# The last layer's routed loop written out two tiles ahead, and its results read back in longer runs

### What does this kernel compute?

```python
xt = x.reshape(-1, embed_dim)
logits = xt @ w_gate
top_logits, sel = jax.lax.top_k(logits, TOP_K)          # TOP_K = 2
probs = jax.nn.softmax(top_logits, axis=-1).astype(x.dtype)
h = jax.nn.silu(jnp.einsum('td,edh->eth', xt, w1)) * jnp.einsum('td,edh->eth', xt, w3)   # 256 hidden values
y = jnp.einsum('eth,ehd->etd', h, w2)
yk = y[sel.T, t_idx[None, :], :]
out = jnp.einsum('ktd,tk->td', yk, probs)
...
x = x + _L3_attn_ref(xn, L3_attn_W) + _L3_ffn_ref(xn, L3_ffn_w_gate, L3_ffn_w1, L3_ffn_w3, L3_ffn_w2)
```

### What does the change do?

In the last layer the loop over 13 turns becomes 39 tiles written out on every engine. TensorE does a tile's first products two tiles ahead of its second product, and turns a tile over four ahead; VectorE fetches the weights four ahead. There are four buffers for loaded tiles instead of three; the fetches of three tiles past the last, which the loop needed, are gone. For b3 the tokens' places in yg are renumbered, so that a partition's four rows of a lot stand side by side in yg; a lot is read by one transfer with both choices (2 KB runs) instead of two (512 byte runs), and VectorE adds the choices of lot i + 1 before it adds lot i to x. The same numbering is used by the layer before it, which reads its own table in the same manner. Semaphore counts that the loop needed at the start are gone. The diff, cut to its core:

```diff
-        steps("b3_dve", [f"{w}{i}" for i in range(NT) for w in "sx"])
+        steps("b3_dve", ["s0"] + [n for i in range(NT) for n in ([f"s{i + 1}"] * (i + 1 < NT) + [f"x{i}"])])
...
-        got3 = GOT[3].rearrange("p (k a d) -> p k a d", k=2, d=P)
+        got3 = GOT[3].rearrange("p (k n) -> p k n", k=2)
 
         def b3_sync(eng):
 
             for k in range(3):
-                eng.wait_ge(s[f"x3_stored{k}"].sem, 16 * TURNS[3])
-            rows = yg[3].rearrange("(k a p) d -> k p a d", k=2, p=P)
+                eng.wait_ge(x3_stored[k], 16 * (M3 // 3))
+            rows = yg[3].rearrange("(k i p a) d -> i p k (a d)", k=2, i=NT, p=P)
             for i in range(NT):
-                for k in range(2):
-                    eng.dma_start(got3[:, k, 4 * i:4 * i + 4, :], rows[k, :, 4 * i:4 * i + 4, :])\
-                       .then_inc(back3[i], 16)
+                eng.dma_start(got3[:, :, i * T:(i + 1) * T], rows[i]).then_inc(back3[i], 16)
...
-            def result(i):
+            def both(i):
+                eng.wait_ge(back3[i], 16)
+                lot = GOT[3][:, i * T:(i + 1) * T]
+                eng.tensor_tensor(lot, lot, GOT[3][:, N + i * T:N + (i + 1) * T], ALU.add).then_inc(st.sem, 1)
+
+            both(0)
+            for i in range(NT):
+                if i + 1 < NT:
+                    both(i + 1)
                 eng.wait_ge(pe.sem, pe.at(f"t{i}"))
                 eng.tensor_tensor(tile(x, i), tile(x, i), bank(i), ALU.add).then_inc(st.sem, 1)
-
-            for i in range(NT):
-                eng.wait_ge(back3[i], 32)
-                lot = GOT[3][:, i * T:(i + 1) * T]
-                eng.tensor_tensor(lot, lot, GOT[3][:, N + i * T:N + (i + 1) * T], ALU.add).then_inc(st.sem, 1)
-                result(i)
...
-                3: [work[:, 18560 + k * 130:18560 + (k + 1) * 130] for k in range(3)]}
+                3: [work[:, a:a + 130] for a in (18560, 18690, 18820, 19456)]}
...
-                 3: [work[:, 18960 + k * 2:18962 + k * 2] for k in range(3)]}
+                 3: [work[:, 18960 + k * 2:18962 + k * 2] for k in range(4)]}
         x_to = {2: [wb[:, 5444 + k:5445 + k].bitcast(U32) for k in range(3)],
-                3: [work[:, 18966 + k:18967 + k].bitcast(U32) for k in range(3)]}
-        T_BANK, Y_BANK = [0, 6, 7], [4, 5, 4]
-        steps("x3_pe", ["g0", "g1", "y0", "g2", "y1", "y2"], TURNS[3], base=1)
-        steps("x3_turned", ["t0", "t1", "t2"], TURNS[3] + 1, base=1)
-        steps("x3_act", ["a0", "a1", "a2"], TURNS[3], base=1)
-        steps("x3_ready", ["r0", "r1", "r2"], TURNS[3] + 1, base=1)
-        steps("x3_dve", ["h0", "h1", "y0", "h2", "y1", "y2"], TURNS[3], base=1)
-        for k in range(3):
-            steps(f"x3_loaded{k}", ["l"], base=1)
-            steps(f"x3_stored{k}", ["l"])
+                3: [work[:, 18968 + k:18969 + k].bitcast(U32) for k in range(3)]}
+        G3_BANK, T_BANK, Y_BANK = [1, 2, 3], [0, 6, 7], [4, 5]
+        M3 = NTILES[3]
+        steps("x3_turned", [f"t{m}" for m in range(M3)])
+        steps("x3_ready", [f"r{m}" for m in range(M3)])
+        steps("x3_pe", ["g0", "g1"] + [n for m in range(M3) for n in ([f"g{m + 2}"] * (m + 2 < M3) + [f"y{m}"])])
+        steps("x3_act", [f"a{m}" for m in range(M3)])
+        steps("x3_dve", ["h0", "h1"] + [n for m in range(M3) for n in ([f"h{m + 2}"] * (m + 2 < M3) + [f"y{m}"])])
+        x3_loaded = [sem(f"x3_loaded{k}") for k in range(4)]
+        x3_stored = [sem(f"x3_stored{k}") for k in range(3)]
...
         def x3_sync(eng):
             rd = s["x3_ready"]
-
-            def load(t, k):
-                eng.dma_start(x_in[3][k], xg[3][bass.ds(t * P, P), :]).then_inc(s[f"x3_loaded{k}"].sem, 16)
-
             eng.wait_ge(scattered[3], 16 * NTOK * CH[3])
-            for k in range(3):
-                load(k, k)
-            for k in range(3):
-                eng.wait_ge(rd.sem, rd.at(f"r{k}"))
-                load(3 + k, k)
-            with eng.Fori(0, TURNS[3] - 1) as i:
-                for k in range(3):
-                    eng.wait_ge(rd.sem, rd.at(f"r{k}", i + 1))
-                    load(i * 3 + 6 + k, k)
+            for m in range(M3):
+                if m >= 4:
+                    eng.wait_ge(rd.sem, rd.at(f"r{m - 4}"))
+                eng.dma_start(x_in[3][m % 4], xg[3][m * P:(m + 1) * P, :]).then_inc(x3_loaded[m % 4], 16)
...
         def x3_pe(eng):
             st, tn, rd, dv = [s[f"x3_{n}"] for n in ("pe", "turned", "ready", "dve")]
 
-            def turn(k, j):
-
-                eng.wait_ge(s[f"x3_loaded{k}"].sem, j * 16 + 17)
-                eng.transpose(ps[:, T_BANK[k], 0:P], x_in[3][k][:, 0:P], ident).then_inc(tn.sem, 1)
-
-            def first(k, i):
-                eng.wait_ge(rd.sem, rd.at(f"r{k}", i))
+            def turn(m):
+
+                eng.wait_ge(x3_loaded[m % 4], 16 * (m // 4 + 1))
+                eng.transpose(ps[:, T_BANK[m % 3], 0:P], x_in[3][m % 4][:, 0:P], ident).then_inc(tn.sem, 1)
+
+            def first(m):
+
+                eng.wait_ge(rd.sem, rd.at(f"r{m}"))
                 for n in range(4):
-                    mm = eng.matmul(ps[:, 1 + k, n * P:(n + 1) * P], x_w[3][k][:, n * P:(n + 1) * P], x_T[3][k],
-                                    start=True, stop=True)
+                    mm = eng.matmul(ps[:, G3_BANK[m % 3], n * P:(n + 1) * P], x_w[3][m % 3][:, n * P:(n + 1) * P],
+                                    x_T[3][m % 3], start=True, stop=True)
                 mm.then_inc(st.sem, 1)
 
-            def second(k, i, at):
-                eng.wait_ge(dv.sem, dv.at(f"h{k}", i))
-
-                eng.wait_ge(dv.sem, dv.at("y0", i) if k == 2 else i * dv.per + dv.base)
+            def second(m, at):
+
+                eng.wait_ge(dv.sem, dv.at(f"h{m}"))
+                if m >= 2:
+                    eng.wait_ge(dv.sem, dv.at(f"y{m - 2}"))
                 for n in range(HID3 // P):
-                    mm = eng.matmul(ps[:, Y_BANK[k], 0:P], x_h[3][k][:, n * P:(n + 1) * P],
+                    mm = eng.matmul(ps[:, Y_BANK[m % 2], 0:P], x_h[3][m % 3][:, n * P:(n + 1) * P],
                                     wa[:, bass.ds(at + 512 + n * P, P)], start=(n == 0), stop=(n == HID3 // P - 1))
                 mm.then_inc(st.sem, 1)
 
-            for k in range(3):
-                turn(k, 0)
-            with eng.Fori(0, TURNS[3]) as i:
-                first(0, i)
-                first(1, i)
-                at = [weights_at(3, e) for e in experts_of(eng, i)]
-                second(0, i, at[0])
-                turn(0, i + 1)
-                first(2, i)
-                second(1, i, at[1])
-                turn(1, i + 1)
-                turn(2, i + 1)
-                second(2, i, at[2])
+            for m in range(3):
+                turn(m)
+            first(0)
+            turn(3)
+            first(1)
+            for m in range(M3):
+                if m % 3 == 0:
+                    at = [weights_at(3, e) for e in experts_of(eng, m // 3)]
+                if m + 2 < M3:
+                    first(m + 2)
+                second(m, at[m % 3])
+                if m + 4 < M3:
+                    turn(m + 4)
 
         def x3_act(eng):
             st, pe = s["x3_act"], s["x3_pe"]
             eng.preload_act_table(ACT.Silu)
-            with eng.Fori(0, TURNS[3]) as i:
-                for k in range(3):
-                    eng.wait_ge(pe.sem, pe.at(f"g{k}", i))
-                    eng.activation(x_sg[k], ps[:, 1 + k, 0:2 * P], ACT.Silu).then_inc(st.sem, 1)
+            for m in range(M3):
+                eng.wait_ge(pe.sem, pe.at(f"g{m}"))
+                eng.activation(x_sg[m % 3], ps[:, G3_BANK[m % 3], 0:2 * P], ACT.Silu).then_inc(st.sem, 1)
 
...
-            def fetch(k, j, e, last=None):
-
-                eng.wait_ge(tn.sem, tn.at(f"t{k}", j))
+            def fetch(m, e):
+
+                k = m % 3
+                eng.wait_ge(tn.sem, tn.at(f"t{m}"))
                 eng.tensor_copy(x_w[3][k], wa[:, bass.ds(weights_at(3, e), 512)])
-                if last is not None:
-                    eng.wait_ge(st.sem, st.at(f"y{k}", last))
-                eng.tensor_copy(x_row[3][k], x_in[3][k][:, P:P + 2])
+                if m >= 4:
+                    eng.wait_ge(st.sem, st.at(f"y{m - 4}"))
+                eng.tensor_copy(x_row[3][m % 4], x_in[3][m % 4][:, P:P + 2])
                 eng.tensor_copy(x_T[3][k], ps[:, T_BANK[k], 0:P]).then_inc(rd.sem, 1)
 
-            def hidden(k, i):
-                eng.wait_ge(ac.sem, ac.at(f"a{k}", i))
-                eng.tensor_tensor(x_h[3][k][:, 0:2 * P], x_sg[k], ps[:, 1 + k, 2 * P:4 * P], ALU.mult)\
+            def hidden(m):
+
+                k = m % 3
+                eng.wait_ge(ac.sem, ac.at(f"a{m}"))
+                eng.tensor_tensor(x_h[3][k][:, 0:2 * P], x_sg[k], ps[:, G3_BANK[k], 2 * P:4 * P], ALU.mult)\
                    .then_inc(st.sem, 1)
 
-            def result(k, i):
-
-                if not isinstance(i, int):
```

(79 more changed lines are left out.)

### What does the profiler show before the change?

One profiled execution on the slowest core, in us unless ns is written; L12 is line 12 of the kernel. 1 busy time (PEld: TensorE's weight loads), 2 busy tenths in 40 slices (PEclk: granted clock), 3 DMA queues, 4 the chain that ended last, 5 costly groups with the idle time before them and its releaser, 6 DMA issues.

```text
span 852.8 us, 13078 instructions
## 1 busy us (share of the span) xinstructions
PE 738.4 (87%) x4450; PEld 450.9 (53%) x4451; DVE 433.0 (51%) x1105; ACT 322.3 (38%) x659; POOL 210.8 (25%) x249
## 2 busy tenths in 40 slices
PE   5998999897899999999999988969999787168882
PEld 2443776342444444555677635747777356057771
DVE  3776443354320212452788535546676648146773
ACT  5341334334442424223566654513233764112110
POOL 0375000775100000010000003612322116734540
PEclk9999999997899999999999999979999999679996
DMA  9996001151135310103553046857664101112224
GB/s 348 422 219 139 1 26 37 50 43 6 31 72 96 65 40 13 37 14 57 92 81 60 3 184 250 204 116 130 116 123 70 50 0 38 54 52 62 66 59 148
DMA packets 88821, 78.37 MB, mean 92 GB/s; under 512 B 8593, under 2 KB 84650, under 8 KB 87872
## 3 DMA queue, kind: packets, MB, share of 16 engines
q1 hardware_dynamic: 83072, 67.71, 32.2%
q0 software_dynamic: 5696, 9.96, 5.4%
HBM read 53.09 MB, written 26.12 MB: 93 GB/s over the span
## 4 chain that ended last, share of the span: by engine, by line
PE 65%; DMA 8%; DVE 8%; ACT 6%; issue 5%; SPq 4%; POOL 3%; DVEq 1%; POOLq 0%; ACTq 0%
PE ps L1584 13%; DMA work<-xg 6%; SPq L2214 3%; PE ps L872 3%; POOL xg L734 3%; PE ps L887 3%; PE ps L888 3%; PE ps L1237 2%; PE ps L1693 2%; PE ps L1228 2%; PE ps L998 2%; PE ps L984 2%; PE ps L986 2%; PE ps L184 2%; PE ps L542 2%
## 5 line engine op out<-in xcount | busy, mean ns | idle before, releaser
L1584 PE MATMUL ps<-work,wb 128*128 128x512 f32 x256 | 112.3, 593 | 0.0
L734 POOL DMA_INDIRECT xg<-work,slots x80 | 82.4, 1030 | 78.6 <-DVE work L658 32.5
L1584 PEld LDWEIGHTS ps<-work,wb 128*128 128x128 f32 x256 | 47.7, 190 | 55.9 <-issue 55.8
L1809 ACT ACTIVATE work<-ps,cols 128x512 f32<-128x512 f32 x32 | 22.0, 687 | 94.3 <-PE ps L1584 94.3
L2428 ACT ACTIVATE work<-ps,work 128x128 f32<-128x128 f32 x96 | 27.4, 368 | 76.8 <-PE ps L2312 76.8
L745 POOL DMA_INDIRECT work<-yg,slots x32 | 32.3, 1011 | 80.2 <-DMA yg<-work 70.8
L1213 POOL DMA_INDIRECT yg<-work x39 | 38.1, 977 | 47.9 <-DVE work L1286 36.9
L2503 DVE TENSOR_TENSOR work<-ps,wb 128x512 f32<-128x512 f32 x64 | 42.0, 682 | 11.5 <-PE ps L2335 11.3
L1261 ACT ACTIVATE work<-ps 128x256 f32<-128x256 f32 x39 | 15.0, 384 | 84.8 <-PE ps L1228 84.8
L1844 ACT ACTIVATE work<-ps 128x1024 f32<-128x1024 f32 x32 | 32.7, 1023 | 34.5 <-PE ps L1668 34.3
L2779 POOL MEMSET work<- 11x4096 bf16 x1 | 3.5, 3504 | 164.0 <-ACT work L1373 164.0
(11 more groups left out here) (341 smaller groups left out, 1625.1 us busy)
## 6 DMA issues: line engine op xcount, KB each, us to landing
wa<-in_w SPq DMA_DIRECT2D x1, 7680.0 KB, 21.8
wa<-in_w SPq DMA_DIRECT2D x1, 6144.0 KB, 18.9
work<-parts_k SPq DMA_DIRECT2D x30, 192.0 KB
work<-parts_r SPq DMA_DIRECT2D x24, 192.0 KB
wa<-parts_q SPq DMA_DIRECT2D x18, 192.0 KB
wa<-parts_k SPq DMA_DIRECT2D x18, 192.0 KB
parts_k<-work SPq DMA_DIRECT2D x24, 128.0 KB, 2.4
wa<-yg SPq DMA_DIRECT2D x12, 256.0 KB, 3.9
```

What stands on the lines that cost most here:

```text
L734: eng.indirect_dma_start(xg[L], bass.IndirectOffsetOnAxis(ap=slots[:, k, t:t + 1], axis=0), rows, None, bounds_check=SLOTS[L] - 1, oob_is_ ...
L1584: mm = eng.matmul(bank(H_BANK[o]), tern[nm][:, k * 512 + o * P:k * 512 + (o + 1) * P], src[k], start=(k == 0), stop=(k == 3))
```

### What were the times without the change?

| what | value |
|---|---|
| median of 3 runs | 857.87 us (856.45 to 858.86) |
| the profiled execution's own time | 854.84 us |
| its span | 852.8 us |
| PE busy | 738.4 us (87%) |
| PEld busy | 450.9 us (53%) |
| DVE busy | 433.0 us (51%) |
| ACT busy | 322.3 us (38%) |
| POOL busy | 210.8 us (25%) |

### What was predicted before the run?

No engine was full in the last layer's routed stage; TensorE would become the bound at 1.69 us a tile. From 857.9 us, 11.1 for the loop and 4 at the end came off, giving 842.8 us, range 836 to 849.

### Did it help?

Run time went down by 2.4%.

The changed kernel took 838.03 us in the median of 4 runs (835.04 to 847.96), beside 857.16 us for the kernel before (4 runs, 856.43 to 858.86); the ratio is 0.9762, with a 95% interval of 0.9729 to 0.9796. (The ratio leaves the run of 847.96 us out, at 0.937 the one with the lowest granted clock.) The profiled execution took 838.60 us, its span is 836.8 us.

What follows compares the result with a forecast made beforehand.

Steps and rivals of the forecast that it cites:

- no engine was full: Last layer's routed stage: in 10 us TensorE's weight loads busy 7.93 us, VectorE 6.98; the rest waiting inside the turn.
- a tile would cost 1.69 us: Last layer's routed stage: TensorE becomes the bound at 1.69 us a tile, in place of 1.97 us.
- 1.57 us of weight loads: Last layer's routed stage: TensorE's 7.93 us busy in a 10 us read, scaled to a tile.
- a gap of 0.74 us: TensorE's wait before the second multiplication, on experts' number and VectorE; half, spread over three tiles, guessed to remain: 0.12 us.
- 11.1: Last layer's loop: 39 tiles take 65.9 us in place of 77.0, 11.1 us less.
- the branch: Last layer's loop: the branch goes, with no separate saving given; the load of three experts' numbers stays once per three tiles.
- the forecast for the old order written out: Last layer's loop written out in old order: instructions cost nothing, a turn stays about 5.9 us, kernel 854 us.
- 15.1 us less: Whole kernel: 11.1 us from the last layer's loop and 4 us at the end, from 857.9 to 842.8 us.
- 4 us, from half the issue time: Kernel's end: four longer-run transfers halve issue time, sums run one lot ahead; last sum some 4 us earlier.
- The lot time of 1.4 us: Kernel's end: VectorE works while TensorE turns, so about 1.4 us a lot in place of 2.5.
- The way to 867 us: Every written-out tile pays a 0.74 us-like gap: 2.31 us a tile, 867 us; chance 0.05 of slower by over 0.3%.
- The other two remarks: Fetches of three unused tiles lie beside the path; the same reordering in the layer before lies off it.

### Why was the prediction right, and where a step of it was off?

**The main cause.** The order of the work on the engines, and behind it the rolled loop's own cost. From the load of the first tile to the end the kernel became 15.6 us shorter: 8.3 by the new order with its buffers, 5.2 by writing the loop out, 3.3 at the end, less 1.2 at the start of the stage. In the rolled loop TensorE did a tile's second product soon after the first products that it hangs on, and stood waiting in two of three tiles while ScalarE and VectorE made the hidden values: 25 waits, 16.2 us on the weight loads. With first products two tiles ahead those waits are gone but for one of 0.8 us at the last tile, and a turn of three tiles falls from 5.93 to 4.79 us. Two runs show it from both sides. The old order written out, in its own buffers, kept 25 such waits (13.1 us) and took 68.8 us from the first to the last result, beside 74.0 before and 60.5 in the changed kernel. The changed loop with no tile ahead, written out and with the new buffers, took 114.3 us for the same stretch and 891.08 us in all, with 39 waits for hidden values in 39 tiles.

**Which engine bounds the stage.** The prediction said that no engine was full, that TensorE would become the bound, and that a tile would cost 1.69 us: 1.57 us of weight loads, and half of a gap of 0.74 us spread over three tiles (0.12 us). Right in direction; the first term was mis-sized. A tile costs 1.59 us (60.5 / 38), so the loop gave 13.5 us in place of 11.1. The 1.57 us came from 10 us in which 70 weight loads ran, where the 39 loads of a turn of 5.92 us make 66; over 50 us of that stage a tile's loads are busy 1.50 us, and 1.46 in the changed kernel. The rest of a tile came to 0.14 us ((40 - 36.39) us over the 24.9 tiles from 770 to 810 us), near the 0.12 foreseen, but it was something else: 0.11 of it are waits of the first products for VectorE's fetch of the weights, 14 waits with 5.2 us in the whole stage. With one tile ahead instead of two that wait is 0.9 us, TensorE's products are busy 56.67 of 57.5 us, the turn takes 4.48 us, and the kernel 835.21 us beside 839.45 in the same set. So TensorE is the bound only there; the first tile ahead is what pays, and the second costs 3.9 us from the first load to the end (87.0 us in the second trace of the changed kernel, 83.1 with one tile ahead): 2.7 in the loop and 1.6 ahead of the first result, less 0.4 at the end. In the loop it asks for each fetched tile a whole tile earlier. That date, and not VectorE's load alone, makes the wait: with one tile ahead VectorE is no less busy (50.41 of 57.5 us, beside 8.59 of 10 in the changed kernel), and the wait is all but gone.

**The loop's own cost.** The prediction let the branch go without a price, and the forecast for the old order written out said that the loop's instructions cost nothing. That was wrong: written out in the old order a turn took 5.48 us in place of 5.93. 0.18 us of it lies between the last second product of a turn and the first products of the next, 0.26 where TensorE waits for hidden values. Of the loop's 13.5 us this is 5.2. So it was partly luck that a sum which gave these instructions no price came within 2.4 us of the loop's gain. The trace shows where these are saved, not by which instruction; that the waits on register values are the 0.26 us was not tried. The Trainium skill (Advanced Engine Details and Errata, Control Flow Timing) gives about 108 ns for a compare-and-branch; the 0.18 us at the turn's boundary has room for that, but no run here times a branch by itself.

**What the prediction left out.** The first result comes 1.2 us later after the first load (9.3 in place of 8.1 us), since one more tile's first products, the third's, stand ahead of it, at the half clock that TensorE still has there (0.50 granted from 752 to 757 us; 4 products take 2.08 us at 752.89 and 1.06 at 758.34). With one tile ahead it is 8.1 us again. That and the longer gain of the loop nearly cancel, which is luck: predicted were 15.1 us less, the marks show 15.6, and a second set of runs 15.0 by the medians (854.42 to 839.45 us) and 15.6 by the ratio (0.9818).

**The end.** Foreseen were 4 us, from half the issue time and from sums one lot ahead; measured 3.3. The issues do take less than half the time (1.91 us for 5.48), but the first sum starts 3.7 us after the first issue in both. With the new transfers and the sums in series the last sum starts 12.9 us after the first issue, beside 13.6 before and 10.2 in the changed kernel. So 2.7 us are VectorE adding one lot's choices while TensorE turns another over, and about 0.6 us are the new transfers, as long as the sums are in series. The lot time of 1.4 us was right for the last one (1.29 us from 832.22 to 833.51), while earlier lots still wait 0.65 us for data. The new transfers, with runs four times as long and half as many, do move data half as fast again: 401 GB/s from 825.5 to 827.5 us, beside 273 with runs of 512 bytes (838 to 840 us in the kernel before), with the DMA engines busy in both (1.04 and 0.94). With the old end put back under the new loop it was 277 GB/s (829 to 831 us). That gained only 0.6 us because sums in series take 2.50 us a lot (844.33 to 846.83 in the kernel before) and soon fall behind the data. With the sums a lot ahead they may be worth more; no run shows that. The Trainium skill (DMA: Bandwidth & Descriptors, Specifications) gives 512 bytes as the least size for full rate; the 273 against 401 GB/s here do not agree with it.

**The other side.** The way to 867 us, a gap of 0.74 us in every written out tile for its instructions, did not come: in the changed kernel's turn from 788.26 to 793.05 us none of the three second products has idle time before it. The other two remarks, that the three fetches past the last tile and the reordering in the layer before lie off the path, were not tried each by itself; in the trace of before the last of those fetches starts after the last result (832.24 and 831.98 us), and with the old numbering put back in both layers the last stage began at 750.7 us, within the spread of the others (745.6 to 754.5).

**The size in the first set.** The first ratio, 0.9762, is 20.4 us of 857.16, almost 5 us more than the marks show, and the second set does not repeat it. The stages ahead are the same code but for the numbering of places in the layer before, and yet the first load is issued between 745.6 and 754.5 us in eight traces, at mean granted clocks of 0.953 and 0.941. The kernel before took 850.25 to 856.48 us in 11 runs on one chip. What makes the clock wander stays open.

### What carries over to other kernels?

When two matmuls of a tile hang on each other through other engines, put another tile's work between them: here, with one tile ahead, 1.45 us of weight loads of other tiles (789.28 to 790.73 us) between a tile's first and second products covered the wait, and one tile was enough. Look ahead no further than the wait asks, since each further tile calls for its inputs earlier; and price a rolled loop by writing it out in the same order, which here gave 0.45 us a turn. When runs wander by more than what is in dispute, compare marks within the stage.

### What was not expected of the hardware?

TensorE's mean granted clock differed from run to run of one kernel (0.943 to 0.954 in 11 runs of the kernel before), and the last stage, behind code that is the same in all of them but for the numbering of places in the layer before, began up to 9 us earlier in one trace (clock 0.953) than in another (0.941).

At the end of the changed kernel the last result waits for GpSimd's scatters, not for TensorE. They follow each other at 1.27 us, and one of them has to land before the result's buffer is free (timeline of the changed kernel):

```profile
818.59 0.97 POOL L1201 DMA_INDIRECT yg<-work  x1 [0.59 <-DVE work L1278]
819.25 0.15 DVE L1277 TENSOR_SCALAR work<-work 128x1 uint32<-128x1 f32 x1 [0.99 <-DMA yg<-work]
...
819.86 0.97 POOL L1201 DMA_INDIRECT yg<-work  x1 [0.31 <-DVE work L1278]
821.14 0.97 POOL L1201 DMA_INDIRECT yg<-work  x1 [0.30 <-issue]
```

At 1.27 us a tile the scatters are not yet what bounds the stage: with one tile ahead a tile takes 1.49 us (4.48 / 3), TensorE's products fill it, and VectorE is busy 1.33 us a tile (50.41 / 38), so both come before the scatters.

Reads of device memory in runs of 512 bytes kept the DMA engines busy (0.94) at 273 GB/s, where runs of 2 KB, in half as many transfers, moved 401 GB/s.
